# A causal-attention sandwich layer on eight cores: causal masks made by GpSimd, projections of blocks 2 to 4 in two pieces, copies on VectorE, a half-unit shift on ScalarE, a narrow state update

## The chip, the cores and the metric

One Trainium2 chip, eight cores. Each core runs the same program on its own window of the input and writes its own 512 tokens; no core talks to another. The metric is the time of the slowest core in microseconds (us), the median of several runs. Per core there are TensorE (PE, with its weight loads PEld), VectorE (DVE), ScalarE (ACT), GpSimd (POOL) and SyncE (SP, which issues all DMAs here).

## What is computed

Batch 2, 2048 tokens, 256 channels, 16 heads of 16. Everything is float32.

```
h = layernorm(x)
q, k = split(h @ W_attn); v = h                       # heads of 16
y  = softmax(causal(q k^T / 4)) v
e  = v[1:] - y[:-1]
qa = -leaky_relu(-q[1:] / 4, 0.02); ka = sigmoid(0.02 * (h @ W_k2)[:-1] / 4)
y2 = tril(qa ka^T) e                                  # linear attention, one token later
x  = x + layernorm((y + y2) @ W_proj)
x  = x + layernorm(ffn(layernorm(x)))                 # gated FFN, 768 hidden, int weights
```

## The kernel before, in words

A core holds a window of 2048 tokens that ends with its own 512, and it works through it in four blocks of 512 queries. Softmax attention is needed for every block, since `e` needs `y` of all earlier tokens; the linear attention is kept as a running state (`run`) and is written out only for the core's own block.

A block is cut into groups of four heads: group q handles block q // 4, heads 4 (q % 4) onwards. The last block is cut into two stretches of 256 queries, so there are 20 groups (0 to 19). A group is a row of **units**, one unit per 128 keys (two chunks of keys per unit in the last two stretches): 4, 8, 12, 7 and 8 units for the five stretches. The last four units of a group in the first three blocks lie on the diagonal: unit u covers 512, 384, 256 and 128 queries there, and 512 elsewhere. In the last two stretches only the last unit lies on the diagonal.

One unit on TensorE is: `scores(q, u, 0)` (two heads), `values` of the unit two before, `scores(q, u, 1)` (two more heads), and then the **steps** that a table gives to this unit. ScalarE makes an exp of each half of the scores (`exp`, L555). The first half of a unit's scores waits for the first exp of the unit before, the second half for the second one. On the diagonal VectorE puts zeros over later keys (`mask`, L760: a minimum with a tile `causal`); `values` of that unit waits for it.

The order of all engines hangs on `schedule()` (L95): a list of (unit, step, arguments), the same list for every engine, each of which carries out its own share of each step. The steps that matter here, n being the block: L is the layernorm of the next block on VectorE; X transposes half of it on TensorE and ScalarE copies it to `xt`; S is one of four projections of 128 channels to q or k (two matmuls of 512 columns, L1044), which ScalarE turns into a high part (L580) and VectorE into a low part (L663) and a largest magnitude (L645); F is half of the projection to `ka` (L1052), of which ScalarE takes an exp or sigmoid (L593), GpSimd adds 1 (L481), step R on VectorE takes the reciprocal (L905) and GpSimd zeroes the tokens before the sequence (L493); B checks a bound on the scores; T transposes a group's result (`o_t`, which `o_evac` copies out of PSUM on VectorE in unit 2 of the next group); after it GpSimd computes `e` (L502); G adds a group's part to the state and M is the same for the own block (L1071); K and V store `ka` and `qa` in parts; A, Y, P, E, N, U, D, Z are the own block's linear attention, output projection and FFN. U(n, m) makes one sixth of the hidden layer: TensorE (L1117), ScalarE exp (L605), four passes on VectorE (L866 to L872).

All steps but L, R, V, E and Z use one of two PSUM banks `aux`, in turn. A step's matmuls wait until the step before last in the list (the one that used the same bank) has been read: `at_least(pe, read[b], use - 1)`.

SP issues all loads and stores in one order, each behind its own wait. The diff leaves that order alone; only the load of `causal` goes. A path for scores that pass a bound (`maxima`) is in the program and is not entered with these inputs.

## Time and profile before

| | us |
|---|---|
| median of 3 runs | 431.29 (430.91 to 432.61) |
| the profiled execution | 435.24 |
| its slowest core (4), first to last instruction | 433.3 |
| the other seven cores | 425.0 to 429.1 |

| engine, core 4 | busy us | share of the span |
|---|---|---|
| TensorE matmuls | 386.0 | 89% |
| ScalarE | 303.5 | 70% |
| VectorE | 226.3 | 52% |
| GpSimd | 60.8 | 14% |

The chain of work that ended last gives 65% of the span to TensorE, 12% to ScalarE and 12% to VectorE. Busy shares are averages over stretches with different limits. Matmuls overlap one another, so the mean of one is longer than the distance to the next; where the text needs what a step costs, it goes by that distance or by the busy time of the group.

### The profile page before, as it was taken

The page shows a single profiled execution, that of the slowest core. Times are in us where ns is not written, and L with a number is a line of the kernel's source. Part 1 is how long each engine was busy: PE and PEld are TensorE (multiplying, and loading weights), DVE is VectorE, ACT ScalarE, POOL GpSimd, SP SyncE. Part 2 cuts the span into 40 slices and gives each one's busy share as a digit, 9 for nine tenths or more (in the row PEclk, how much of TensorE's full clock was granted, in tenths as well). Part 3 has the DMA queues.
Part 4 walks back from the last instruction along what each step waited for, and adds up shares of the span by engine and source line. Part 5 has one row for each costly group of instructions (what it writes and reads, how often), then busy time and mean ns, then how long its engine had stood idle before and what let it go on. Part 6 is the DMA issues. An engine that isn't in the chain of part 4 may idle for free.

```text
span 433.3 us, 8980 instructions; the slowest of 8 cores (425.0 to 433.3 us)
## 1 busy us (share of the span) xinstructions
PE 386.0 (89%) x3490; PEld 168.7 (39%) x3490; DVE 226.3 (52%) x597; ACT 303.5 (70%) x372; POOL 60.8 (14%) x74
## 2 busy tenths in 40 slices
PE   7777999798989989899998989999999997997982
PEld 2333344222325323233332234554455543545452
DVE  3566376586562496443554223323326687754645
ACT  1136467769776898778989899889886895492041
POOL 6004022220102031000410011010000012100010
PEclk9788899989999999999999999999999998999998
DMA  6678324302180002303303262420100000000000
GB/s 152 112 223 205 113 68 130 88 2 73 44 226 14 13 26 75 104 7 85 86 2 110 80 154 74 129 45 6 40 8 2 8 2 8 2 26 2 0 2 28
DMA packets 35557, 27.85 MB, mean 64 GB/s; under 512 B 10913, under 2 KB 34722, under 8 KB 35490
## 3 DMA queue, kind: packets, MB, share of 16 engines
q1 hardware_dynamic: 35506, 27.19, 23.3%
q8 instruction: 30, 0.49, 0.5%
q14 instruction: 21, 0.17, 0.2%
HBM read 16.69 MB, written 10.49 MB: 63 GB/s over the span
## 4 chain that ended last, share of the span: by engine, by line
PE 65%; ACT 12%; DVE 12%; issue 9%; DMA 2%; DVEq 0%; ACTq 0%; SPq 0%
PE o_ps L989 22%; PE s_ps L972 14%; ACT probs L555 9%; PE aux_ps L1044 8%; PE aux_ps L1052 4%; PE aux_ps L1071 4%; PE s_ps L1184 2%; PE aux_ps L1062 2%; DMA x_block<-in_x 2%; PE aux_ps L1117 2%; PE aux_ps L1126 1%; DVE e_padded L868 1%; PE aux_ps L1094 1%; DVE probs L760 1%; PE aux_ps L1099 1%
## 5 line engine op out<-in xcount | busy, mean ns | idle before, releaser
L555 ACT ACTIVATE probs<-s_ps 128x1024 f32<-128x1024 f32 (+3 forms) x312 | 272.3, 929 | 45.1 <-PE s_ps L972 43.1
L989 PE MATMUL o_ps<-probs,v_and_one 128*32 128x256 f32 (+3 forms) x1728 | 152.0, 449 | 4.0 <-DVE probs L760 2.6
L972 PE MATMUL s_ps<-q_stack,k_stack 52*128 52x256 f16 (+3 forms) x864 | 112.2, 308 | 13.6 <-ACT probs L555 12.4
L972 PEld LDWEIGHTS s_ps<-q_stack,k_stack 52*128 52x128 f16 x864 | 33.1, 93 | 137.6 <-ACT probs L555 96.8
L760 DVE TENSOR_TENSOR probs<-probs,causal 128x256 f32<-128x256 f32 x128 | 54.5, 462 | 24.9 <-ACT probs L555 24.4
L989 PEld LDWEIGHTS o_ps<-probs,v_and_one 128*32 128x32 f32 x1728 | 41.1, 109 | 46.8 <-issue 32.3
L502 POOL TENSOR_TENSOR e_padded<-v_next,y_padded 128x256 f32<-128x256 f32 (+1 forms) x20 | 12.9, 643 | 197.8 <-DVE y_padded L775 181.9
L1044 PE MATMUL aux_ps<-xn_t,w_all 128*128 128x512 f32 x64 | 36.3, 699 | 0.5 <-ACT xn_t L573 0.5
L580 ACT ACTIVATE parts_sb<-aux_ps,part_scale 128x512 f16<-128x512 f32 x16 | 11.0, 688 | 21.2 <-PE aux_ps L1044 21.2
L663 DVE SCALAR_TENSOR_TENSOR parts_sb<-aux_ps,part_scale,parts_sb 128x512 f16<-128x512 f32 x16 | 12.0, 750 | 26.4 <-ACT parts_sb L580 26.2
L905 DVE RECIPROCAL ka_exp<-ka_exp 128x256 f32<-128x256 f32 x12 | 20.3, 1725 | 4.5 <-issue 4.5
L493 POOL TENSOR_SCALAR ka_tokens<-ka_exp,valid 128x256 f32<-128x256 f32 x16 | 14.9, 934 | 49.2 <-DVE ka_exp L905 29.9
L751 DVE COPY o_t<-o_ps 128x512 f32<-128x512 f32 (+1 forms) x20 | 11.6, 578 | 15.3 <-PE o_ps L989 11.3
L1071 PE MATMUL aux_ps<-e_padded,ka_tokens 128*128 128x64 f32 x128 | 18.4, 282 | 0.0
L1044 PEld LDWEIGHTS aux_ps<-xn_t,w_all 128*128 128x128 f32 x64 | 12.4, 214 | 14.1 <-issue 12.5
L1071 PEld LDWEIGHTS aux_ps<-e_padded,ka_tokens 128*128 128x128 f32 x128 | 15.9, 191 | 3.6 <-issue 3.2
L1052 PE MATMUL aux_ps<-w_all,xn_t 128*128 128x256 f32 x64 | 17.2, 418 | 0.0
L918 DVE SCALAR_TENSOR_TENSOR local_products<-aux_ps,qa_unscale,before 128x512 f32<-128x512 f32 x16 | 12.0, 748 | 9.9 <-PE aux_ps L1085 9.6
L481 POOL TENSOR_SCALAR ka_exp<-ka_exp 128x512 f32<-128x512 f32 x6 | 9.2, 1534 | 53.4 <-ACT ka_exp L593 53.4
L1062 PE MATMUL aux_ps<-ident_f,o_t 128*128 128x128 f32 x64 | 11.2, 287 | 5.4 <-DVE o_t L751 5.4
L597 ACT CAST x1n_t_hi<-aux_ps 128x512 f16<-128x512 f32 x2 | 1.2, 582 | 20.7 <-PE aux_ps L1109 20.7
L767 DVE TENSOR_SCALAR inv_sum<-aux_ps 128x16 f32<-128x16 f32 (+1 forms) x20 | 3.4, 168 | 20.7 <-PE aux_ps L1062 20.5
(130 smaller groups left out, 335.2 us busy)
## 6 DMA issues: line engine op xcount, KB each, us to landing
parts_dram<-parts_sb SPq DMA_DIRECT2D x20, 256.0 KB, 2.2
k_stack<-parts_dram SPq DMA_DIRECT2D x16, 192.0 KB, 3.5
q_stack<-parts_dram SPq DMA_DIRECT2D x16, 192.0 KB, 3.7
parts_dram<-parts_sb SPq DMA_DIRECT2D x20, 128.0 KB, 1.9
x_block<-in_x SPq DMA_DIRECT2D x4, 512.0 KB, 7.2
xn_dram<-xn_block SPq DMA_DIRECT2D x4, 512.0 KB, 5.0
v_next<-xn_dram SPq DMA_DIRECT2D x12, 128.0 KB, 2.7
ka_stack<-parts_dram SPq DMA_DIRECT2D x4, 192.0 KB, 3.6
```

Source lines behind the costliest of these rows:

```text
L493: nc.gpsimd.tensor_scalar(kan[:, n % 2, i], kex[:, i], valid[:, tile:tile + 1], None, ALU.mult).then_inc(kan_ready, 1)
L502: nc.gpsimd.tensor_tensor(e[:, 0:k, :, 0:D], vnext[:, q % 2, 0:k].rearrange("p i (j d) -> p i j d", d=D), y[:, 0:k, :, 0:D], ALU.subtract) ...
L555: nc.scalar.activation(pr[:, unit % PRING, half, :, t0:t1], s_ps[:, 2 * half:2 * half + 2, t0:t1], ACT.Exp, scale=exp_scale).then_inc(prob ...
L663: last = nc.vector.scalar_tensor_tensor(hi_lo[:, s, 1], src, scale, hi_lo[:, s, 0], ALU.mult, ALU.subtract).then_inc(lo_ready, 1)
L760: nc.vector.tensor_tensor(tile, tile, causal[:].unsqueeze(1).to_broadcast([P, 2, P]), ALU.min).then_inc(masked, 1)
L905: nc.vector.reciprocal(kex[:, i], kex[:, i]).then_inc(inverse_ready, 1)
L972: last = nc.tensor.matmul(s_ps[:, 2 * half + odd, at + t0:at + LEN[q]], ks[of, pair, chunk * P:(chunk + 1) * P], qs[of, pair, OFF[q] + t0: ...
L989: last = nc.tensor.matmul(o_ps[PAD * j:PAD * (j + 1), q % 2, t0:LEN[q]], va[:, chunk, v0:v0 + PAD], pr[:, unit % PRING, j // 2, j % 2, at ...
L1044: last = nc.tensor.matmul(bank, w[:, k, c0:c0 + P], xt[:, k], start=(k == 0), stop=(k == KT - 1))
L1052: last = nc.tensor.matmul(bank[:, i * C:(i + 1) * C], xt[:, k, tok], w[:, k, 0:C], start=(k == 0), stop=(k == KT - 1))
L1062: last = nc.tensor.transpose(bank[:, i * P:(i + 1) * P], ot[:, i * P:(i + 1) * P], idf[:])
L1071: last = nc.tensor.matmul(bank[:, r * CG:(r + 1) * CG], kan[:, n % 2, c0 + c, m * P:(m + 1) * P], e[:, c, :, 0:D], start=(c == 0), stop=(c ...
```

## The change

1. **Masks.** VectorE's minimum with `causal` goes, with the tile and its load. GpSimd does `affine_select` in place on `probs`, two heads of 128 keys by 128 queries at a time, as the first thing it does in the unit.
2. **Two pieces.** For blocks 2 to 4 (n = 1, 2, 3) the first matmul of each S is a step of its own, `s`, one unit earlier, and the first half of each F is `f`. The bank is opened by the first piece and handed over by the second. The table is written anew; among other things F of a block moves to the first group of that block, and R of block 2 moves from units 0 to 3 of group 4 to units 4 to 7.
3. **Copies.** For those blocks VectorE, not ScalarE, copies the transposed input (X) and makes the high parts of S and K; GpSimd makes those of V.
4. **ScalarE's other steps** (F, N, U) come after the first exp of the next unit, no longer after the second exp of their own.
5. **Narrow state update.** G and M load 64 of the 128 channels as weights and write 64 partitions; the state is kept as two half tiles.

```diff
-    add(q + 2, [(s, "S", (2, s)) for s in range(4)])
-    add(q + 3, [(0, "F", (2, 0)), (1, "F", (2, 1)), (2, "B", (2,))])
+    add(q + 2, [(0, "S", (2, 0)), (1, "s", (2, 1)), (2, "S", (2, 1)), (4, "s", (2, 2)), (5, "S", (2, 2)), (7, "s", (2, 3))])
+    add(q + 3, [(0, "S", (2, 3)), (4, "B", (2,))])
...
+        def half_of(q):
+
+            return slice(q % 2 * CG, (q % 2 + 1) * CG)
...
-                for dst, name in ((causal, "causal"), (idb, "ident_bf"), (idh, "ident_h"), (later_t, "later_t"), (before, "before"), (own, "own"), (valid, "valid")):
+                for dst, name in ((idb, "ident_bf"), (idh, "ident_h"), (later_t, "later_t"), (before, "before"), (own, "own"), (valid, "valid")):
...
+                def mask(q, u):
+                    unit = FIRST[q] + u
+                    for half in range(2):
+                        pool.wait_ge(probs_ready, 2 * unit + half + 1)
+                        for at, chunk in chunks_of(q, u):
+                            t0 = at + first_query(q, chunk)
+                            tile = pr[:, unit % PRING, half, :, t0:t0 + P]
+                            nc.gpsimd.affine_select(tile, tile, [[0, 2], [1, P]], ALU.is_ge, fill=no_weight, base=0, channel_multiplier=-1).then_inc(masked, 1)
+
+                def high_of_qa(m):
+
+                    pool.wait_ge(lo_ready, 4 * NQ + 2 * m + 1)
+                    pool.wait_ge(qa_ready, m + 1)
+                    pool.wait_ge(stored[2 * m + Q], 2 * 16 * NQ)
+                    nc.gpsimd.tensor_scalar(hi_lo[:, 2 * m + Q, 0], qat[:, m], scale_of(Q), None, ALU.mult).then_inc(hi_ready, 1)
...
                         nc.scalar.activation(pr[:, unit % PRING, half, :, t0:t1], s_ps[:, 2 * half:2 * half + 2, t0:t1], ACT.Exp, scale=exp_scale).then_inc(probs_ready, 1)
+                        if half == 0 and unit:
+                            steps(unit - 1)
...
                     for u in range(UNITS[q]):
                         exp(q, u)
-                        steps(FIRST[q] + u)
+                steps(ALL - 1)
                 steps(ALL)
...
-                    dve.wait_ge(hi_ready, i + 1)
+                    scale = KA_UNIT if name == "K" else scale_of(s % 2)
+                    if n and name != "V":
+                        dve.wait_ge(stored[s], 2 * 16 * n)
+                        nc.vector.tensor_scalar(hi_lo[:, s, 0], src, scale, None, ALU.mult).then_inc(hi_ready, 1)
...
+                    elif name == "X" and args[0]:
+                        bank, done, use = taken(name, *args)
+                        nc.vector.tensor_copy(xt[:, args[1]], bank).then_inc(done, 1)
...
-                        nc.vector.tensor_tensor(run[:, g], run[:, g], bank[:, 0:CG], ALU.add).then_inc(done, 1)
+                        nc.vector.tensor_tensor(run[half_of(q), g], run[half_of(q), g], bank[half_of(q), 0:CG], ALU.add).then_inc(done, 1)
...
-                                last = nc.tensor.matmul(bank[:, r * CG:(r + 1) * CG], kan[:, n % 2, c0 + c, m * P:(m + 1) * P], e[:, c, :, 0:D],
-                                                        start=(c == 0), stop=(c == chunks - 1))
+                                last = nc.tensor.matmul(bank[half_of(q), r * CG:(r + 1) * CG], kan[:, n % 2, c0 + c, q % NG * CG:(q % NG + 1) * CG], e[:, c, :, 0:D],
+                                                        start=(c == 0), stop=(c == chunks - 1), tile_position=(0, q % 2 * CG), skip_group_check=True)
```

The table decides more than its lines tell, so here is what stands on the engines at three places. On TensorE, at the start of group 6 (projections of block 3, n = 2), in the kernel before; `o_ps` is `values`, `s_ps` are scores, `aux_ps` from `w_all` is S:

```order
L972 MATMUL s_ps<-q_stack,k_stack 128x512 x2
L1044 MATMUL aux_ps<-xn_t,w_all 128x512 x2
L972 MATMUL s_ps<-q_stack,k_stack 128x512 x2
L989 MATMUL o_ps<-probs,v_and_one 32x128 x4
L972 MATMUL s_ps<-q_stack,k_stack 128x512 x2
L1044 MATMUL aux_ps<-xn_t,w_all 128x512 x2
L972 MATMUL s_ps<-q_stack,k_stack 128x512 x2
L989 MATMUL o_ps<-probs,v_and_one 32x512 x4
L972 MATMUL s_ps<-q_stack,k_stack 128x512 x2
L1044 MATMUL aux_ps<-xn_t,w_all 128x512 x2
```

and in the changed kernel:

```order
L1055 MATMUL aux_ps<-xn_t,w_all 128x512
L997 MATMUL s_ps<-q_stack,k_stack 128x512 x2
L1014 MATMUL o_ps<-probs,v_and_one 32x256 x4
L997 MATMUL s_ps<-q_stack,k_stack 128x512 x2
L1055 MATMUL aux_ps<-xn_t,w_all 128x512
L997 MATMUL s_ps<-q_stack,k_stack 128x512 x2
L1014 MATMUL o_ps<-probs,v_and_one 32x128 x4
L997 MATMUL s_ps<-q_stack,k_stack 128x512 x2
L1055 MATMUL aux_ps<-xn_t,w_all 128x512
L997 MATMUL s_ps<-q_stack,k_stack 128x512 x2
```

Each unit now carries one projection matmul instead of two.

On GpSimd, in group 4, the first of block 2 (`ka_exp` is step F's share, `ka_tokens` step R's, `e_padded` follows T), before:

```order
L481 TENSOR_SCALAR ka_exp<-ka_exp 128x512
L502 TENSOR_TENSOR e_padded<-v_next,y_padded 128x16x16
L481 TENSOR_SCALAR ka_exp<-ka_exp 128x512
L502 TENSOR_TENSOR e_padded<-v_next,y_padded 128x16x16 x2
L493 TENSOR_SCALAR ka_tokens<-ka_exp,valid 128x256 x4
```

and changed:

```order
L507 AFFINE_SELECT probs<-probs 128x2x128 x2
L486 TENSOR_SCALAR ka_exp<-ka_exp 128x512
L498 TENSOR_SCALAR ka_tokens<-ka_exp,valid 128x256
L507 AFFINE_SELECT probs<-probs 128x2x128 x2
L498 TENSOR_SCALAR ka_tokens<-ka_exp,valid 128x256
L507 AFFINE_SELECT probs<-probs 128x2x128 x2
L498 TENSOR_SCALAR ka_tokens<-ka_exp,valid 128x256
L507 AFFINE_SELECT probs<-probs 128x2x128 x2
L498 TENSOR_SCALAR ka_tokens<-ka_exp,valid 128x256
```

The masks of units 4 to 7 stand between the four products of step R, and those of units 5 to 7 behind the second `ka_exp`.

On ScalarE, where groups 17 and 18 meet (`x1n_t_hi` is step N, `y_padded` and `e_padded` are step U of m = 0 to 2), before:

```order
L555 ACTIVATE probs<-s_ps 128x1024 x88
L597 CAST x1n_t_hi<-aux_ps 128x512
L555 ACTIVATE probs<-s_ps 128x1024 x2
L605 ACTIVATE y_padded<-aux_ps 128x256
L555 ACTIVATE probs<-s_ps 128x1024 x2
```

and changed:

```order
L585 ACTIVATE probs<-s_ps 128x1024 x89
L626 CAST x1n_t_hi<-aux_ps 128x512
L585 ACTIVATE probs<-s_ps 128x1024 x2
L634 ACTIVATE y_padded<-aux_ps 128x256
L585 ACTIVATE probs<-s_ps 128x1024 x2
```

Each step stands one exp later.

## Rows read from the trace of the kernel before

**Rows 1.** Cores: span and mean granted TensorE clock.

```profile
core 4: 433.3 us, clock 0.968
```

**Rows 2.** Stretches: length; busy PE, PEld, DVE, ACT, POOL; clock; DMA; GB/s.

```profile
35.80:76.80 41.00, 37.44 (x249) 15.40 (x248) 24.54 (x58) 27.38 (x42) 8.82 (x9) 0.92 0.45 123
76.80:150.60 73.80, 67.33 (x495) 24.32 (x494) 41.19 (x99) 56.52 (x73) 11.71 (x12) 0.98 0.24 65
150.60:249.80 99.20, 92.17 (x684) 29.70 (x680) 50.53 (x106) 88.41 (x109) 14.30 (x15) 1.00 0.22 64
...
346.40:378.70 32.30, 28.64 (x331) 15.71 (x332) 25.71 (x44) 21.44 (x26) 6.92 (x13) 0.95 0.02 4
```

**Rows 3.** Groups by line and form: count, busy us, mean ns, idle before.

```profile
L555 ACT ACTIVATE probs<-s_ps 128x1024 f32<-128x1024 f32 x240 | 232.6, 1027 | 31.8 <-PE s_ps L972 30.5
...
L989 PEld LDWEIGHTS o_ps<-probs,v_and_one 128*32 128x32 f32 x1728 | 41.1, 109 | 46.8 <-issue 32.3 <-ACT probs L555 2.9
...
L1071 PE MATMUL aux_ps<-e_padded,ka_tokens 128*128 128x64 f32 x128 | 18.4, 282 | 0.0
...
L1071 PEld LDWEIGHTS aux_ps<-e_padded,ka_tokens 128*128 128x128 f32 x128 | 15.9, 191 | 3.6 <-issue 3.2
...
L663 DVE SCALAR_TENSOR_TENSOR parts_sb<-aux_ps,part_scale,parts_sb 128x512 f16<-128x512 f32 x16 | 12.0, 750 | 26.4 <-ACT parts_sb L580 26.2
```

**Rows 4.** Timeline of PE: start, us, count, idle before and its releaser.

```profile
86.94 0.63 PE L1062 MATMUL aux_ps<-ident_f,o_t 128*128 128x128 f32 x4 [2.81 <-DVE o_t L751]
...
90.10 1.85 PE L989 MATMUL o_ps<-probs,v_and_one 128*32 128x512 f32 x8
...
112.42 1.98 PE L1044 MATMUL aux_ps<-xn_t,w_all 128*128 128x512 f32 x4
...
117.57 1.06 PE L989 MATMUL o_ps<-probs,v_and_one 128*32 128x512 f32 x8
...
129.40 1.07 PE L989 MATMUL o_ps<-probs,v_and_one 128*32 128x512 f32 x8 [0.80 <-DVE probs L760]
...
160.95 0.39 PE L972 MATMUL s_ps<-q_stack,k_stack 52*128 52x512 f16 x2 [0.50 <-ACT probs L555]
...
182.75 0.63 PE L1062 MATMUL aux_ps<-ident_f,o_t 128*128 128x128 f32 x4 [1.08 <-DVE o_t L751]
```

**Rows 5.** Timeline of DVE ahead of the wait at 86.94.

```profile
82.76 3.37 DVE L905 RECIPROCAL ka_exp<-ka_exp 128x256 f32<-128x256 f32 x2 [3.73 <-issue]
```

**Rows 6.** Timeline of ACT in group 6, and from group 13's last unit on.

```profile
114.44 0.69 ACT L580 ACTIVATE parts_sb<-aux_ps,part_scale 128x512 f16<-128x512 f32 x1 [0.80 <-PE aux_ps L1044]
...
278.23 11.50 ACT L555 ACTIVATE probs<-s_ps 128x1024 f32<-128x1024 f32 x12 [0.30 <-PE s_ps L972]
```

**Rows 7.** Groups on GpSimd, by line and form: count, busy us, mean ns.

```profile
L493 POOL TENSOR_SCALAR ka_tokens<-ka_exp,valid 128x256 f32<-128x256 f32 x16 | 14.9, 934 | 49.2 <-DVE ka_exp L905 29.9 <-ACT ka_exp L593 19.3
...
L481 POOL TENSOR_SCALAR ka_exp<-ka_exp 128x512 f32<-128x512 f32 x6 | 9.2, 1534 | 53.4 <-ACT ka_exp L593 53.4
...
L513 POOL TENSOR_TENSOR half_hidden_lo<-w_int,ka_tokens 128x256 f16<-128x256 f32 x9 | 6.1, 682 | 23.5 <-ACT ka_tokens L562 23.1
...
L511 POOL CAST ka_tokens<-w_int 128x256 f16<-128x256 f32 x6 | 2.4, 398 | 31.1 <-DVEq L874 31.1
```

**Rows 8.** Timeline of DVE at the masks of group 13.

```profile
279.12 1.42 DVE L760 TENSOR_TENSOR probs<-probs,causal 128x256 f32<-128x256 f32 x4
```

**Rows 9.** Timeline of PE at the masked values of group 13.

```profile
280.69 0.86 PE L989 MATMUL o_ps<-probs,v_and_one 128*32 128x256 f32 x16
```

**Rows 10.** Timeline of ACT at step U of m = 3, group 18.

```profile
361.32 0.39 ACT L605 ACTIVATE e_padded<-aux_ps 128x256 f32<-128x256 f32 x1 [0.77 <-PE aux_ps L1117]
361.65 1.02 ACT L555 ACTIVATE probs<-s_ps 128x1024 f32<-128x1024 f32 x1
```

**Rows 11.** Timeline of DVE, last pass of that step U.

```profile
364.39 0.42 DVE L872 SCALAR_TENSOR_TENSOR w_int<-aux_ps,e_padded 128x256 f32<-128x256 f32 x1
```

**Rows 12.** Timeline of PE, step U of m = 4, same bank.

```profile
364.87 0.40 PE L1117 MATMUL aux_ps<-x1n_t_hi,w_gate_sb 128*128 128x256 f16 x1 [1.57 <-DVE w_int L872]
```

More of the change, by code:

```diff
@@ L334, in own_place_free @@
         def own_place_free(engine):
-            step_up(engine, "B", OWN)
+            step_up(engine, "F", OWN, 1)
             engine.wait_ge(kan_ready, TPB * NQ)
@@ L525, in _ @@
                 nc.gpsimd.memset(gm[:], 0.0).then_inc(pads, 1)
+                pool.wait_ge(pads, 6)
+                nc.gpsimd.memset(run[:], 0.0).then_inc(pads, 1)
+                no_weight = pool.to_reg(0.0)
                 for unit in range(-1, ALL + 1):
+                    q = max([p for p in range(GROUPS) if FIRST[p] <= unit], default=0)
+                    if 0 <= unit < ALL and PACK[q] * (unit - FIRST[q]) >= DIAG[q]:
+                        mask(q, unit - FIRST[q])
                     if unit in CONVERT:
```

118 lines of the change are left out of this document (58 added, 60 removed).

## The prediction, made before the changed kernel ran

> **What bounds the kernel now.** The cores and spans come first: core 4 is the slowest and sets the time [rows 1]. Then the busy time by stretch [rows 2]: blocks 1, 2, 3 of queries (groups 0 to 3, 4 to 7, 8 to 11) and, in the own block, the stretch with step U. TensorE is busy 91 to 93% of the first three, but ScalarE has 88.4 of 99.2 us in block 3, so neither can be taken alone. A plain unit of 512 queries is 1.64 us on TensorE (two halves of scores at 0.39 and `values` at 1.06 [rows 4], each less an overlap of some 0.07 with its neighbour) and two exps of 1.03 on ScalarE [rows 3], which in a row come at about 0.96 (11.50 for twelve [rows 6]), 1.93 together: ScalarE sets it, and TensorE waits, in the pattern of 160.95 [rows 4]. A unit with S or F is 1.64 + 1.92 = 3.56 on TensorE (1.98 less the overlap, at 112.42 [rows 4]), and there ScalarE waits for the projection [rows 6]. The two kinds alternate, and each engine loses in the units of the other. That is what the two pieces address.
>
> TensorE is idle 3.6, 6.5 and 7.0 us in the three blocks, 17.1 in all [rows 2]. Three waits with other causes stand out: 2.81 and 1.08 for `o_t`, 0.80 for a mask [rows 4].
>
> **The change, part by part.** The sum is made against the profiled execution, 435.24, which lies 3.95 above the median of 431.29; the difference is then taken off the median.
>
> *Waits that go.* The 2.81 us at 86.94 come from step R: VectorE makes two reciprocals, 3.37 us, before it copies `o_t` [rows 5]. The new table puts R into units 4 to 7, behind that copy. After this wait the clock is at its lower level for some 4 us: `values` takes 1.85 where 1.06 is usual [rows 4]. Two such steps, 1.6 us in all, go with it. The 1.08 at 182.75 is a chain of S on VectorE ahead of `o_t`, now spread; the 0.80 at 129.40 is a mask that VectorE was late with. Together -6.3 us. Late next are the masks on GpSimd, below.
>
> *Two pieces, copies off ScalarE.* Of the 17.1 us of idle time 12.4 are then left, the many short waits for exps. Full-width units in blocks 2 and 3 without a TensorE step number 21 of 48 before and 12 after, from the two tables. Nine fewer at 0.3 (1.93 less 1.64) to 0.5 (at 160.95 [rows 4]) are 2.7 to 4.5 us; I take 3.6, and 0.6 for ScalarE's two copies of X in block 1, which stood between exps. -4.2 us. The moved matmuls cost what they did. VectorE's new passes (some 0.7 us each, as its low part [rows 3]) lie beside TensorE's, with one exception: S of block 2 now ends in unit 9 and its check B reads the result in unit 10. High part, low part, largest magnitude and products are 2.9 us, TensorE gets there after 2.0: +0.9 us.
>
> *Narrow state update.* 128 matmul records take 18.4 us, 0.144 each, though 64 columns move in each [rows 3], so the weight load sets the distance. A load of 128 columns lasts 191 ns and one of 32 columns 109 ns [rows 3]: 82 ns for 96 columns, 55 ns for 64. 128 x 0.055 = 7.0 us at most, and zero if something else sets the distance. Part of it lies in units where the exps bound; I take 6.1. -6.1 us. The page "TensorE: Matmul & The Clock Gate" of the Trainium skill (LDWEIGHTS) has the load's time as columns / 1.2 in ns, so 53 ns less for 64 columns. The slope of the two rows agrees with it, the time itself does not (109 ns for 32 columns), so by the page the same 6.1 come out.
>
> *Masks on GpSimd.* No row shows `affine_select`. Its price M per 128x256 piece is bounded by a cast of that size, 0.40, and by a product with a per-partition operand, 0.93; the addition of a constant is 1.53 for twice the size, 0.77 [rows 7]. I take 0.55, between the cast and the subtraction at 0.68 [rows 7], since it reads one tile and decides per element. The masks have two units of time before `values` needs them, and mostly this hides them. Where not: (a) Group 4. There the masks of units 5 to 7 queue behind the second `ka_exp` of F (1.5 us) and one product of step R each (0.93) [rows 7], in units that shrink to 1.4 and 1.1 us of TensorE work. F's exp on ScalarE ends 1.4 us into unit 5; 1.5 + 0.93 + 2M later mask 5 is ready, at 5.0, while TensorE is there at 3.65; masks 6 and 7 are late by 0.8 and 0.85 more. +3.0 us, and 0.5 for the clock. (b) Groups 2 and 3, where every unit is masked and a group has 5.8 us of TensorE work: GpSimd needs 8M, and 0.8 for `e` as the subtraction of [rows 7] and a little more, = 5.2. +0.3 us. (c) The own block: four pieces after the last unit. VectorE ended them at 280.54 and `values` began at 280.69 [rows 8, 9]. The second exp of that unit is the first of the twelve from 278.23 and ends at 279.2 [rows 6]; GpSimd ends at 279.3 + 2M = 280.4. Nothing at this M. Sum +3.8 us.
>
> *ScalarE's half-unit shift.* This helps nobody in the stretch with U and costs there. The exp of U at m = 3 began at 361.32, at once after its matmuls; in the new order the exp at 361.65 goes first, and it ends at 362.67 [rows 10]: 1.35 later. VectorE's four passes end at 364.81 [rows 11], and only then may U of m = 4 use the bank: TensorE already waits 1.57 us for it [rows 12]. So the shift adds its full 1.35 there. In the same way I get 1.0 at step N, 1.2 over m = 0 to 2 (two banks share that delay), 1.0 from m = 4 to the A behind it and 1.2 at D. +5.8 us, queued behind it the scores, so ScalarE too. Each of the five is at most the 1.35 of one exp and at least nothing; with only the two that stand behind a wait already in the trace it would be 2.5 us.
>
> Sum: -6.3 - 4.2 + 0.9 - 6.1 + 3.8 + 5.8 = -6.1. Against the profiled execution 429.1, against the median **425.2 us**.
>
> **Rivals.** *Cheap masks, cheap shift*: M at 0.40 saves 1.0 us of (a) and 0.3 of (b), the shift costs 3 rather than 5.8: -10.2, 421 us. The gap between 0.40 and 0.93 leaves room for it; the three U waits in the trace speak against. *Weight load does not set the distance*: the 0.144 is then a cost per record, and 64 columns change nothing: -6.1 + 6.1 = 0, 431.3 us. For it speaks that `values` and G switch the shape of the array back and forth; against it the equal slopes above. *Masks bind* (the other side): if M is 0.78 or more, GpSimd needs 8M + 0.8 = 7.0 us per group in groups 2 and 3 and is the bound there; at 0.93 it is 8.2 against some 6.3 (1.9 x 2 = 3.8 us), the masks of group 4 cost 2.2 more, and in the own block each of eight groups waits 0.7 and D's stretch 1.5, 7 us in all. That is +13 on the sum, 438 us; it turns slower than before from about M = 0.78, which is where the constant addition stands [rows 7]. The page "GPSIMD Engine Reference" of the Trainium skill (Engine selection) says elementwise work on a tile belongs on VectorE, with GpSimd about twice as slow for two inputs and near line rate for one. Its first half is this rival, its second half the forecast. *The order does not move*: ruled out by the rows of order shown.
>
> **How the numbers follow.** Forecast 0.46 (its own range 421 to 430), cheap masks and shift 0.20, weight load 0.14, masks bind 0.15, something else 0.05. A measurement here tells 0.5% from no change, 2.2 us. Faster than 429.1: the forecast but for its upper end, 0.42, and the cheap case, 0.20: 0.62. Within: 0.14 + 0.04 + 0.02 = 0.20. Slower: 0.15 and 0.03 of the rest, 0.18. The range leaves out half of the binding case and the end of the cheap one: 417.5 to 435.
>
> **What would show it.** The masks: mean of the `affine_select` group, and waits of `values` on it, in group 4 above all. The state update: 128 records at some 9 to 11 us busy, PEld below 191 ns. The pieces: waits of TensorE on exps in blocks 2 and 3 down from 12.4 to some 8 us; block 2 about 3 to 4 us shorter, block 3 about 2. The shift: the stretch from N to D some 5 us longer than its 32.3, with waits of about 3 us before U of m = 4. Wrong would be a clock that stays at its lower level in group 4 for longer, or a stretch of U that is not longer at all.

## The result, and the profile after

| | us | ratio to before |
|---|---|---|
| kernel before, beside it | 431.94 (430.67 to 434.52) | |
| changed kernel | 434.62 | 1.0046, 95% interval 1.0027 to 1.0066 |
| profiled execution of the changed kernel | 435.1 | |

The forecast was 425.2, faster. The changed kernel is slower by half a per cent, 2.0 us by the ratio. Its time lies inside the range, 417.5 to 435.0, at its upper end, but it moved the other way than forecast; that it fell inside is luck, as the sum below shows.

The cores of the profiled execution, slowest and fastest (span, granted TensorE clock):

```profile
core 1: 433.4 us, clock 0.963
...
core 5: 426.0 us, clock 0.984
```

Where the time went is best seen by stretch, from the first scores of a group to the first scores of the next. These are medians over the eight cores, taken from their timelines of TensorE; one core's start or one slow matmul phase then counts little. (The recorded expectations below count some groups from the second half of their first scores, so that up to 1.4 us stand in the neighbouring group there; the sum of two neighbours is the same.)

| groups | before | changed | difference |
|---|---|---|---|
| 0 to 3 (block 1) | 40.5 | 35.6 | -4.9 |
| 4 to 7 (block 2) | 73.3 | 71.6 | -1.7 |
| 8 to 11 (block 3) | 99.1 | 103.0 | +3.9 |
| 12 to 15 | 59.9 | 58.5 | -1.4 |
| 16 and 17 | 38.2 | 37.9 | -0.3 |
| 18 | 25.7 | 30.8 | +5.1 |
| 19 to the end | 59.4 | 60.7 | +1.3 |
| sum of the rows | 396.1 | 398.1 | +2.0 |

One thing moves time between the rows without costing any: the new table takes F of block 2 (two steps of 1.92, 3.8 us of TensorE) out of block 1 (groups 1 and 2) and puts it into group 4, and F of block 3 out of group 7 into group 8. So block 1 gained only some 1.1 us of its 4.9, and block 3, which takes in 3.8 us of work, shows no gain of its own: 99.1 + 3.8 = 102.9, measured 103.0. The forecast of a block 3 about 2 us shorter had left this out; even allowing for it, the 2 us of gain in block 3's own work are missing.

TensorE's idle time, by what ended it, says what was exchanged for what (medians over the cores, from the first scores on). Waits for exps fell from 14.7 to 10.3 us and waits for `o_t` from 5.5 to 2.0. Waits for masks rose from 2.6 to 4.9, for `w_int` (step U) from 3.1 to 6.7, for the input of N and X (`x1n_t_lo`, `xn_block`) from 2.8 to 5.7. All idle time together went from 39.0 to 41.2, and the time that TensorE spent at its lower clock from 15.5 to 22.7.

The stretches of [rows 2] in the changed kernel (same columns):

```profile
66.87:141.13 74.26, 68.31 (x496) 22.46 (x496) 30.59 (x71) 53.99 (x67) 23.77 (x45) 0.95 0.25 65
141.13:246.28 105.15, 99.97 (x699) 31.10 (x696) 43.86 (x81) 85.31 (x101) 33.14 (x52) 0.95 0.20 60
341.20:378.60 37.40, 28.46 (x329) 15.19 (x328) 22.75 (x36) 21.04 (x26) 9.55 (x21) 0.95 0.01 3
```

These stretches are of the slowest core of each kernel. VectorE and ScalarE have less to do in blocks 2 and 3, as meant. The clock is the surprise: 0.95 where [rows 2] have 0.98 and 1.00. The last stretch, N to D, is 37.4 against 32.3 us, the five microseconds forecast.

The groups that the prediction named (count, busy us, mean ns, idle before):

```profile
L507 POOL TENSOR_SCALAR_AFFINE_SELECT probs<-probs 128x256 f32<-128x256 f32 x128 | 50.5, 407 | 103.7 <-ACT probs L585 102.8
...
L1107 PE MATMUL aux_ps<-e_padded,ka_tokens 128*64 128x64 f32 x128 | 12.1, 235 | 0.0
...
L1107 PEld LDWEIGHTS aux_ps<-e_padded,ka_tokens 128*64 128x64 f32 x128 | 9.3, 142 | 4.8 <-issue 4.6
```

A mask costs 0.407 us on GpSimd, the cheap end of the bounds (0.40 to 0.93), and as much as VectorE took ([rows 8], 1.42 for four, queued). The state update fell from 18.4 to 12.1 us, its weight load from 191 to 142 ns.

The timeline of TensorE shows the waits that are left, and what follows them (the first row is the wait of check B of block 2):

```profile
58.68 0.24 PE L1093 MATMUL aux_ps<-head_of_channel,peak_prod 128*1 128x8 f32 x4 [0.91 <-DVE peak_prod L711]
...
84.48 0.85 PE L1014 MATMUL o_ps<-probs,v_and_one 128*32 128x384 f32 x8 [1.34 <-POOL probs L507]
...
100.18 1.06 PE L1014 MATMUL o_ps<-probs,v_and_one 128*32 128x512 f32 x8 [2.38 <-POOL probs L507]
...
102.77 1.51 PE L1014 MATMUL o_ps<-probs,v_and_one 128*32 128x384 f32 x8
...
104.43 2.08 PE L1055 MATMUL aux_ps<-xn_t,w_all 128*128 128x512 f32 x2
...
166.48 1.09 PE L1084 MATMUL aux_ps<-ident_f,xn_block 128*128 128x128 f32 x4 [2.16 <-DVE xn_block L666]
...
174.86 1.75 PE L1014 MATMUL o_ps<-probs,v_and_one 128*32 128x512 f32 x8
176.54 0.39 PE L997 MATMUL s_ps<-q_stack,k_stack 52*128 52x512 f16 x2
...
363.26 0.28 PE L1153 MATMUL aux_ps<-x1n_t_hi,w_gate_sb 128*128 128x256 f16 x1 [2.92 <-DVE w_int L896]
```

The wait at 84.48 was forecast (1.35). Those at 100.18 and 166.48 were not. Behind the first a piece of S takes 2.08 in place of 1.12; behind the second everything runs at half speed for ten microseconds, until 176.54. On core 5 the same wait stands ahead of the same matmuls, and there the clock stayed at its upper level:

```profile
163.82 0.63 PE L1084 MATMUL aux_ps<-ident_f,xn_block 128*128 128x128 f32 x4 [2.16 <-DVE xn_block L666]
...
169.56 0.39 PE L997 MATMUL s_ps<-q_stack,k_stack 52*128 52x512 f16 x2
```

The work takes 5.74 us there, against 10.06 on core 1. So the 2.16 us of waiting cost 6.5 on core 1 and no more than themselves on core 5; all eight cores have this wait, and groups 8 and 9 together take from 54.7 us (core 5) to 59.0 and 59.1 (cores 1 and 4). What decides how long the clock of a core stays low after the same wait is not shown. The time of a kernel is that of its slowest core, so it goes with the unlucky ones. In the fence of core 1 the last row is the wait of U of m = 4 for its bank: 1.57 in [rows 12], 2.92 now, which is the 1.35 added that the prediction had.

Why the masks at 100.18 are late can be read from three other queues. GpSimd:

```profile
98.59 0.72 POOL L523 TENSOR_TENSOR e_padded<-v_next,y_padded 128x256 f32<-128x256 f32 x1 [10.10 <-DVE xn_t L922]
99.27 1.48 POOL L507 TENSOR_SCALAR_AFFINE_SELECT probs<-probs 128x256 f32<-128x256 f32 x4
```

VectorE at the layernorm's last pass:

```profile
91.13 1.37 DVE L666 TENSOR_SCALAR xn_block<-x_block,mv 128x256 f32<-128x256 f32 x4
```

and SP's queue (DMAs when they are issued):

```profile
92.53 0.38 SPq L360 DMA_DIRECT2D xn_dram<-xn_block  x1
96.19 0.91 SPq L407 DMA_DIRECT2D v_next<-xn_dram  x2
```

`e` of group 4 needs `y`, there since 94.2, and `v_next`. That is loaded from `xn_dram` only after the normalised block has been stored, and the store waits for the layernorm's last pass, which ends at 92.5. So `e` starts at 98.59, and four masks stand behind it, the first of which could have run at about 97. In the kernel before `e` waited for the same load, until 107.71, with no mask behind it on GpSimd, and G, which needs `e`, came at 109.17 without a wait:

```profile
107.71 0.73 POOL L502 TENSOR_TENSOR e_padded<-v_next,y_padded 128x256 f32<-128x256 f32 x1 [15.93 <-DMA v_next<-xn_dram]
```

The name in brackets at 98.59 (VectorE's `xn_t`) is the last thing that happened to end before, not what `e` waited for.

### The profile page after: what moved, and what is told of

The parts are those of the page before. It is cut to its first block, busy times and chain, and to the rows that moved or that the text cites. A ratio compares the mean times of both kernels' runs of the same rounds, so it can differ in the third digit from the quotient of the medians.

```text
span 433.4 us, 8986 instructions; the slowest of 8 cores (426.0 to 433.4 us)
## 1 busy us (share of the span) xinstructions
PE 385.5 (89%) x3490; PEld 160.3 (37%) x3490; DVE 190.9 (44%) x489; ACT 292.8 (68%) x350; POOL 113.0 (26%) x205
## 3 DMA queue, kind: packets, MB, share of 16 engines
q1 hardware_dynamic: 35362, 27.12, 23.2%
## 4 chain that ended last, share of the span: by engine, by line
PE 69%; DVE 10%; ACT 9%; issue 8%; POOL 2%; DVEq 0%; ACTq 0%; POOLq 0%
PE o_ps L1014 22%; PE s_ps L997 16%; PE aux_ps L1055 8%; ACT probs L585 7%; PE aux_ps L1064 4%; PE s_ps L1169 2%; PE s_ps L1220 2%; PE aux_ps L1098 2%; PE aux_ps L1107 2%; PE aux_ps L1153 2%; PE aux_ps L1162 1%; DVE e_padded L892 1%; DVE y_padded L892 1%; PE aux_ps L1084 1%; PE aux_ps L1130 1%
## 5 line engine op out<-in xcount | busy, mean ns | idle before, releaser
L997 PE MATMUL s_ps<-q_stack,k_stack 52*128 52x256 f16 (+3 forms) x864 | 114.8, 311 | 10.9 <-ACT probs L585 9.3
L507 POOL TENSOR_SCALAR_AFFINE_SELECT probs<-probs 128x256 f32<-128x256 f32 x128 | 50.5, 407 | 103.7 <-ACT probs L585 102.8
L523 POOL TENSOR_TENSOR e_padded<-v_next,y_padded 128x256 f32<-128x256 f32 (+1 forms) x20 | 12.4, 619 | 104.9 <-DVE y_padded L798 94.8
L1055 PE MATMUL aux_ps<-xn_t,w_all 128*128 128x512 f32 x64 | 37.4, 682 | 0.0
L688 DVE TENSOR_SCALAR parts_sb<-aux_ps,part_scale 128x512 f16<-128x512 f32 x12 | 9.0, 751 | 43.7 <-PE aux_ps L1055 43.7
L1064 PE MATMUL aux_ps<-w_all,xn_t 128*128 128x256 f32 x64 | 19.0, 432 | 0.6 <-ACT ka_exp L622 0.6
L1064 PEld LDWEIGHTS aux_ps<-w_all,xn_t 128*128 128x128 f32 x64 | 12.3, 207 | 5.0 <-issue 2.3
L1055 PEld LDWEIGHTS aux_ps<-xn_t,w_all 128*128 128x128 f32 x64 | 10.5, 199 | 8.2 <-issue 5.8
L1169 PE MATMUL s_ps<-probs 128*128 128x512 bf16 x34 | 10.4, 482 | 3.1 <-DVE probs L963 3.1
L1153 PE MATMUL aux_ps<-x1n_t_hi,w_gate_sb 128*128 128x256 f16 x24 | 6.0, 276 | 7.9 <-DVE w_int L896 4.9
```

The lines of the kernel that those rows point to most:

```text
L507: nc.gpsimd.affine_select(tile, tile, [[0, 2], [1, P]], ALU.is_ge, fill=no_weight, base=0, channel_multiplier=-1).then_inc(masked, 1)
L523: nc.gpsimd.tensor_tensor(e[:, 0:k, :, 0:D], vnext[:, q % 2, 0:k].rearrange("p i (j d) -> p i j d", d=D), y[:, 0:k, :, 0:D], ALU.subtract) ...
L997: last = nc.tensor.matmul(s_ps[:, 2 * half + odd, at + t0:at + LEN[q]], ks[of, pair, chunk * P:(chunk + 1) * P], qs[of, pair, OFF[q] + t0: ...
L1055: last = nc.tensor.matmul(bank, w[:, k, c0:c0 + P], xt[:, k], start=(k == 0), stop=(k == KT - 1), skip_group_check=True)
L1064: last = nc.tensor.matmul(bank[:, i * C:(i + 1) * C], xt[:, k, tok], w[:, k, 0:C], start=(k == 0), stop=(k == KT - 1), skip_group_check=True)
L1153: last = nc.tensor.matmul(bank[:, half * HALF:(half + 1) * HALF], wt[:, k, m * P:(m + 1) * P], part[:, k], start=(k == 0 and part is xh), ...
```

## The experiments

Each kernel was timed beside the kernel before. Kernels are compared by these ratios; 0.001 is 0.43 us, and the difference of two of these kernels is good to about 1.5 to 2.5 us.

**1. The half-unit shift undone**

```diff
                         nc.scalar.activation(pr[...], s_ps[...], ACT.Exp, scale=exp_scale).then_inc(probs_ready, 1)
-                        if half == 0 and unit:
-                            steps(unit - 1)
...
                         exp(q, u)
-                steps(ALL - 1)
+                        steps(FIRST[q] + u)
```

> The changed kernel with one part undone: ScalarE makes its steps (F, N, U) after the second exp of their own unit again, as before. Theory: in the changed kernel the stretch from the start of group 18 to that of group 19 takes 30.6 to 30.9 us on three cores against 25.7 before on two of them, and TensorE waits 4.9 us for `w_int` ahead of U; the shift is the whole of it, so the stretch falls back to about 25.7 and the time to 429.5, 5 us below the changed kernel. My sum had 5.8 for the shift, N to D. Rival: the masks and the new order of VectorE are the cause in that stretch, or the shift is worth as much elsewhere (F's exps later let scores go first): then the stretch or the time stays within 1 us of the changed kernel's 434.6.

Measured: 422.76 us, ratio 0.9766 (0.9725 to 0.9806). Against the changed kernel's 1.0046 that is 12 us, more than twice what I expected. Group 18 falls from 30.8 to 26.3 and the end from 60.7 to 59.5, as expected. The rest is in groups where I had expected nothing: group 4 from 18.5 to 17.5, 8 from 26.9 to 25.2, 9 from 29.8 to 27.9, 10 from 24.4 to 23.9. TensorE at the transposes that waited 2.16 us:

```profile
164.55 0.63 PE L1082 MATMUL aux_ps<-ident_f,xn_block 128*128 128x128 f32 x4 [0.76 <-DVE xn_block L664]
```

They wait 0.76, and at 0.63 the clock is at its upper level; so it is on all eight cores. F's exp, one exp earlier, sets off a chain, which the next experiment bears out: GpSimd's addition of 1, R's reciprocals, the layernorm behind them on VectorE, the transposes.

**2. The shift for F alone**

The step list is split: F after the first exp of the next unit, N and U after the second exp of their own.

```diff
+                        if half == 0 and unit:
+                            steps(unit - 1, late=True)
...
+                        steps(FIRST[q] + u, late=False)
...
-                        if name in BANKLESS:
+                        if name in BANKLESS or late not in (None, name == "F"):
```

> The changed kernel in which ScalarE shifts F alone by half a unit and makes N and U after the second exp of their own unit. It splits the 10 to 12 us that the whole shift costs. Theory: two mechanisms. N and U behind one exp more: group 18 falls from 30.8 to 26.8 us and the last group from 60.7 to 59.6, 5 us. F's exp later, so GpSimd's addition, R, the layernorm of block 4 and its transposes later: groups 8 and 9 stay at 26.0 and 30.7, 4 of the 5 other us stay. Time 5 us below the changed kernel, 429.5. Rival: the cost in groups 8 and 9 is not F's (but noise between cores or the clock's own doing): then groups 8 and 9 fall with N and U, and the time is that of the kernel without shift, 423.

Measured: 428.94 us, ratio 0.9905 (0.9867 to 0.9943), 6.1 below the changed kernel. Groups 8 and 9 stay at 26.8 and 29.3, group 18 is 26.3, the end 59.5. So N and U behind one exp more cost about 6 us, and F the other 6. The rival is out. By the rows of the table, which are medians over the cores, F's share is only 3.1 us (390.2 against 387.1). The slowest core, which sets the time, takes 59.1 us in groups 8 and 9, where six others take 56.1 or 56.2: the clock behind the wait accounts for most of the rest.

**3. The layernorm of block 4 earlier**

```diff
-    add(q, [(8, "L", (3, 0)), (9, "L", (3, 1)), (10, "L", (3, 2)), (11, "X", (3, 0))])
+    add(q, [(0, "L", (3, 0)), (1, "L", (3, 1)), (2, "L", (3, 2)), (11, "X", (3, 0))])
```

> The changed kernel with one table entry moved: the layernorm of block 4 (step L, n = 3) in units 0 to 2 of group 8 in place of units 8 to 10; its transposes X stay in unit 11 and the next. Theory: in the changed kernel L comes behind the four reciprocals of R and ends 2.16 us after TensorE wants to transpose, at 166.48, and TensorE's clock is at its lower level from there to 176.5 (scores 0.61 for 0.39): 2.16 of wait and 4.4 of slow matmuls, worked out from the durations at either level. Both go: group 8 from 26.4 to about 24, group 9 from 32.6 to about 28.5, the time 6 us below the changed kernel, 428.5. Rival: the clock falls in that stretch whatever is done, or the wait moves to R or to `o_t` behind L in units 0 to 2: then at most 2 us are gained, 432.5 or more.

Measured: 428.28 us, ratio 0.9899 (0.9865 to 0.9934), 6.3 below. TensorE no longer waits at the transposes, and the first piece of S behind them takes its 1.12:

```profile
164.95 0.66 PE L1084 MATMUL aux_ps<-ident_f,xn_block 128*128 128x128 f32 x4
...
168.34 1.12 PE L1055 MATMUL aux_ps<-xn_t,w_all 128*128 128x512 f32 x2
```

Without the wait ahead the clock does not fall there, on any of the eight cores. Groups 8 and 9 are 24.6 and 27.9, 52.5 together on each core. Runs 1 and 3 take away the same loss from two ends, and their gains don't add.

**4. `e` two units later on GpSimd**

```diff
-                    for name, args in steps_after(unit):
+                    late = [step for step in steps_after(unit - 2) if step[0] == "T" and NG <= step[1][0] < OWN_Q]
+                    here = [step for step in steps_after(unit) if not (step[0] == "T" and NG <= step[1][0] < OWN_Q)]
+                    for name, args in late + here:
```

> The changed kernel with one order changed on GpSimd alone: `e` of groups 4 to 11 is made two units later, behind two more masks, so that no mask queues behind its wait for `v_next`. Nothing moves on VectorE or in the DMA queue. Theory (the queue on GpSimd is the cause): the wait of 2.38 us at 100.18 goes, G waits at most 0.5 us for `e`, 4 us less, 430.5. If instead VectorE's layernorm is what is late there, nothing changes: 434.6. If `e` two units later makes TensorE wait at G in every group, it is slower, up to 437.

Measured: 431.50 us, ratio 0.9974 (0.9945 to 1.0004), 3.1 below. Group 5 falls from 20.0 to 16.5. The `values` that waited 2.38 us, and `e` behind the masks on GpSimd:

```profile
99.10 1.06 PE L1016 MATMUL o_ps<-probs,v_and_one 128*32 128x512 f32 x8
```

```profile
99.29 0.41 POOL L507 TENSOR_SCALAR_AFFINE_SELECT probs<-probs 128x256 f32<-128x256 f32 x1 [0.80 <-DMA v_next<-xn_dram]
99.67 0.73 POOL L523 TENSOR_TENSOR e_padded<-v_next,y_padded 128x256 f32<-128x256 f32 x1
```

No order changed on VectorE or in the DMA queue, so it was the queue on GpSimd. The later groups did not need it, and there it costs: group 7 rises from 14.4 to 15.0, group 10 from 24.4 to 25.9. In groups 8 and 10 G now waits 1.9 and 1.7 us for `e`, where I had expected 0.5 at most. The 3.1 us are therefore a net figure. The wait in group 8 stands ahead of the transposes and takes most of theirs (0.76 is left), so group 9 falls too, from 29.8 to 27.9.

**5. The layernorm of block 3 earlier**

```diff
-    add(q + 1, [(i, "L", (2, i)) for i in range(3)] + [(4, "X", (2, 0)), (5, "X", (2, 1)), (7, "s", (2, 0))])
+    add(q, [(i, "L", (2, i)) for i in range(3)])
+    add(q + 1, [(4, "X", (2, 0)), (5, "X", (2, 1)), (7, "s", (2, 0))])
```

> The changed kernel with one table entry moved: the layernorm of block 3 (step L, n = 2) in units 0 to 2 of group 4 in place of group 5. Theory: in the changed kernel `values` at 100.18 waits 2.38 us for masks that stand on GpSimd behind `e`, and `e` waits for its load of `v_next`, which stands behind the store of the normalised block, which stands behind L. With L 20 us earlier `e` runs as soon as VectorE has `y`, the masks are in time, and the clock does not fall (it is at its lower level from 101.5 to 106.5, another 2.5 us): group 5 from 19.8 to about 15, the time some 4.9 below the changed kernel, 430. Rival: VectorE with L in units 0 to 2 of group 4 is late with `o_t` or with R, and the gain is given back there: within 1.5 us of 434.6.

Measured: 433.89 us, ratio 1.0023 (0.9991 to 1.0054). The rival holds: group 5 falls from 20.0 to 16.4, and group 4 rises from 18.5 to 21.8. The layernorm now stands on VectorE ahead of the addition that frees TensorE's bank:

```profile
75.01 1.49 PE L1065 MATMUL aux_ps<-w_all,xn_t 128*128 128x256 f32 x4 [1.73 <-DVE state L805]
```

and here too matmuls behind the wait are slow (1.49 where 1.13 is usual). The same wait was bought elsewhere.

**6. Whole projections**

```diff
-                    if name == "s":
-                        projection(bank, *args, [0])
-                        return
-                    if name == "f":
-                        tokens(bank, *args, [0])
-                        return
+                    if name in "sf":
+                        return
...
-                        last = projection(bank, *args, range(KT) if args[0] == 0 else [1])
+                        last = projection(bank, *args, range(KT))
...
-                        last = tokens(bank, *args, range(2) if args[0] == 0 else [1])
+                        last = tokens(bank, *args, range(2))
```

> The changed kernel with whole projections: both matmuls (or both halves) of S and F of blocks 2 to 4 at the place of the second piece, nothing else moved. Theory by my forecast: the two pieces are worth 3.6 us, so 438 here. Rival, from the changed kernel's trace: a pair of pieces takes 2 x 1.06 where a whole step takes 1.92, 0.2 more, in 18 pairs 3.6 us of TensorE time; with TensorE as the bound the pieces gain nothing net: 434 to 435.

Measured: 430.85 us, ratio 0.9978 (0.9955 to 1.0001), 2.9 below the changed kernel. Both expectations are too high: the two pieces are a loss. A whole S here (core 1), and one piece in the changed kernel, each with the scores behind it:

```profile
104.50 1.98 PE L1055 MATMUL aux_ps<-xn_t,w_all 128*128 128x512 f32 x4
106.42 0.39 PE L997 MATMUL s_ps<-q_stack,k_stack 52*128 52x512 f16 x2
```

```profile
176.86 1.12 PE L1055 MATMUL aux_ps<-xn_t,w_all 128*128 128x512 f32 x2
177.92 0.39 PE L997 MATMUL s_ps<-q_stack,k_stack 52*128 52x512 f16 x2
```

1.92 against twice 1.06: every extra step on TensorE takes 0.20 us beside its matmuls, 18 pairs, 3.6 us. What the pieces save is read from the group of scores, at the end of the row (waits for exps), whole and changed:

```profile
L997 PE MATMUL s_ps<-q_stack,k_stack 52*128 52x256 f16 (+3 forms) x864 | 112.5, 310 | 13.4 <-ACT probs L585 11.8 <-DMA q_stack<-parts_dram 0.4
```

```profile
L997 PE MATMUL s_ps<-q_stack,k_stack 52*128 52x256 f16 (+3 forms) x864 | 114.8, 311 | 10.9 <-ACT probs L585 9.3 <-DMA q_stack<-parts_dram 0.5
```

2.5 us. Lost 3.6, saved 2.5: 1.1 net by the traces, 2.5 by the sum of the stretches (398.1 against 395.6), 2.9 by the ratios, good to 1.3.

**7. The masks on VectorE again**

`mask` and the tile `causal` are put back as before, at the end of the unit on VectorE; GpSimd's is taken out.

> The changed kernel with the masks on VectorE again (the minimum with `causal`, at the end of the unit), all else as changed. Theory: GpSimd's masks cost 2.2 us in group 4 (waits of 1.34, 0.40, 0.45) and 2.4 plus slow matmuls in group 5; VectorE's would queue behind the reciprocals of R (1.7 us each in units 4 to 7 of groups 4, 8 and 10) and behind the layernorm, 10 us of work in 8 us of units in group 4, so they cost as much or more there: 435 to 439 against the changed kernel's 434.6. Rival: the move of the masks is what made the change slower; then this gives 430 or less.

Measured: 442.74 us, ratio 1.0284 (1.0247 to 1.0321), 10 us above the changed kernel. The direction is that of the theory, the size larger. Beside group 4 (waits of 0.80 and 1.09, the latter below), the masks of group 8 stand between the passes of the late layernorm (both rows of core 1):

```profile
91.84 0.42 PE L1013 MATMUL o_ps<-probs,v_and_one 128*32 128x128 f32 x8 [1.09 <-DVE probs L780]
...
166.48 0.85 PE L1013 MATMUL o_ps<-probs,v_and_one 128*32 128x384 f32 x8 [1.59 <-DVE probs L780]
```

Block 3 takes 107.8 us there, against 103.0, and block 1 39.8, against 35.6, which the theory had not named. In this table GpSimd is the place for the masks.

**8. The narrow state update alone, on the kernel before**

```diff
-                                last = nc.tensor.matmul(bank[:, r * CG:(r + 1) * CG], kan[:, n % 2, c0 + c, m * P:(m + 1) * P], e[:, c, :, 0:D],
-                                                        start=(c == 0), stop=(c == chunks - 1))
+                                last = nc.tensor.matmul(bank[half_of(q), r * CG:(r + 1) * CG], kan[:, n % 2, c0 + c, q % NG * CG:(q % NG + 1) * CG], e[:, c, :, 0:D],
+                                                        start=(c == 0), stop=(c == chunks - 1), tile_position=(0, q % 2 * CG), skip_group_check=True)
```

> The kernel before with the narrow state update alone (64 channels as weights, 64 partitions out, state in two half tiles). Theory: the distance of the 128 records is set by the weight load; 0.144 becomes 0.095 each, 6.3 us of TensorE busy time less as in the changed kernel, and since TensorE sets the pace in most units where G stands, 5 to 6.1 us less time: ratio 0.986 to 0.988, some 426. Rival: half of those units are bound by ScalarE's exps, so that no more than 3 us come out: ratio 0.993 or more.

Measured: 427.02 us, ratio 0.9906 (0.9872 to 0.9939), 4 us faster, between the two. Its group of matmuls:

```profile
L1078 PE MATMUL aux_ps<-e_padded,ka_tokens 128*64 128x64 f32 x128 | 11.7, 230 | 0.0
```

By stretch the gain is regular: each of groups 5 to 11 is 0.4 us shorter (15.6 to 15.2, 21.4 to 21.0, 17.1 to 16.7, 22.4 to 22.0, and so on), each of 13 to 16 is 0.3 shorter. The rows of the table sum to 5.8 less (390.3), the ratio says 2.6 to 5.5. That some of it does not come through, or that the sum of medians is too kind, these runs don't tell apart.

**9. The masks on GpSimd alone, on the kernel before**

The kernel before with `mask` moved to GpSimd as in the diff ahead, and no other part.

> The kernel before with its masks on GpSimd (`affine_select`) and nothing else changed: old table, old steps. Theory: the gain of the masks on GpSimd in the changed kernel (8 us against VectorE's) belongs to the new table, in which R and the layernorm share units with masks. In the old table VectorE was late with masks by 0.8 us at one place; on GpSimd the masks of group 5 queue behind `e` and its load of `v_next` here too, 2 to 5 us with the clock. So 0 to 4 us slower than before, 433. Rival: GpSimd is the better place in any table: 3 us faster or more, 428.

Measured: 430.32 us, ratio 0.9936 (0.9908 to 0.9963), 2.8 us faster: neither the slowdown expected nor quite the rival's 3 or more. The groups show two effects. Group 6 rises from 21.4 to 23.2: a mask behind `e` makes `values` wait 1.13 us, the theory's mechanism one group later. On five of the eight cores slow matmuls follow, and the group takes 23.2 to 23.4; on the other three it takes 21.8. Group 4 falls from 18.9 to 14.4, though step R is where it was. The reason is not what a mask costs, as group 4's own masks come four units later. VectorE's two reciprocals, in this kernel:

```profile
73.68 3.36 DVE L909 RECIPROCAL ka_exp<-ka_exp 128x256 f32<-128x256 f32 x2 [0.77 <-issue]
```

In [rows 5] the same instructions have 3.73 us of "issue" idle ahead of them. On all eight cores of the kernel before it is 3.5 to 4.3 us, and group 4 grows with it: 18.3 us on the core with 3.47, 19.4 on the one with 4.27. Experiment 8 kept the pause (2.7 to 4.2) and kept group 4 long (18.5). In this kernel the long one stands at group 8 (3.62), where nobody waits. Groups 4, 8 and 12 begin behind a jump, past the code of `maxima` that is not entered. What the DMA engines moved for instructions in core 4 of the kernel before, from 79.0 to 82.8, while VectorE stood still:

```profile
q8 instruction: 1, 0.02, 2.0%
q14 instruction: 1, 0.01, 0.5%
```

In the short pause of this kernel, 70.0 to 73.7, no such row appears; in its long one both do. Over this kernel, the one before and that of experiment 8, every long pause at group 4 or 8, on all 24 cores, holds a packet of q14, mostly one of q8 too, and 23 of the 24 short ones hold neither. So the long pause goes with a load of code behind a jump; that the load is its cause, and the number of instructions what places it, is argued, not shown. The page "Advanced Engine Details and Errata" of the Trainium skill (ISA Cache) has every engine but TensorE keep its instructions in two cache lines of 256, which fits a jump that sometimes needs a load; how many instructions lay between was not counted here.

**10 to 12. Versions that put these together**

The first: the shift undone, the layernorm of block 4 early, `e` of groups 4 to 11 two units later.

> The changed kernel with three changes together: ScalarE's steps unshifted, block 4's layernorm in units 0 to 2 of group 8, and GpSimd's `e` of groups 4 to 11 two units later. Theory: the last two were worth 6.3 and 3.1 us alone; without the shift the transposes at the start of group 9 no longer wait, so of the 6.3 some 0.6 to 1 is left, and group 5 falls from 18.8 to 15.3: 422.8 less 4 = 418.8. Rival: with the other waits gone the exps bind and less than 2 us come out: 421 or more.

Measured: 419.28 us, ratio 0.9722 (0.9688 to 0.9757). The median is 3.5 us below that of the first experiment, near the 4 expected; by the ratios it is 1.9, good to 2.3, which would be the rival's. Group 5 is 16.5.

The second: `e` later for group 4 alone, and whole projections.

> The kernel with the three mends (steps unshifted, block 4's layernorm early, `e` two units later), but `e` later for group 4 alone, and with whole projections at the place of the second piece. Theory: a step on TensorE carries a fixed share of 0.20 us (two pieces 2 x 1.06, one whole 1.92), 18 pairs, 3.6 us; the mended kernel is bound by TensorE, so 2 to 3.6 come out; and `e` in time for groups 7 and 10 gives 0.6 and 0.5. So 3 to 4.5 below the mended kernel's 419.3: 415.5. Rival: with whole steps the exps bind again in the plain units and eat the gain: 418.5 to 419.

Measured: 417.22 us, ratio 0.9626 (0.9584 to 0.9668). By the ratios 4.1 us are gained, within the 3 to 4.5 expected; by the medians it is 2.1 (the kernel before took 431.51 beside the first version and 433.32 beside this one). With 2.3 us of uncertainty these runs don't decide between the expectation and its rival. Block 2 came to 66.7 from 67.8, block 3 to 97.9 from 99.0; waits for exps rose to 12.2 us from 9.9. This is the fastest kernel of the study, 3.7% faster than the kernel before.

The third adds to it the four products of R of block 2 in units 0 to 3 of group 5 on GpSimd.

> The kernel with the mends and whole projections, and besides GpSimd's four products of step R of block 2 made four units later, in units 0 to 3 of group 5, so that the masks of group 4 stand behind no product. Theory: the three waits of `values` on masks in group 4 (0.43, 0.40, 0.45) and the wait of 0.53 for an exp behind them go: group 4 from 18.9 to 17.1 us, the time 1.3 to 1.8 below the 417.2 of the kernel without this, 415.6; a ratio to the kernel before of 0.959 or 0.960. Rival: the second `ka_exp` (1.5 us), which stays ahead of those masks, is what makes them late, and the exps bind next: group 4 stays above 18.4.

Measured: 418.68 us, ratio 0.9685 (0.9646 to 0.9724), no gain. The three waits on masks ahead of group 5 are gone, and group 5 takes the time back: G now waits 1.64 us for `e`, which starts at 99.79, and groups 4 and 5 together take 33.1 us, against 33.0:

```profile
100.62 0.65 PE L1105 MATMUL aux_ps<-e_padded,ka_tokens 128*64 128x64 f32 x8 [1.64 <-issue]
```

When `v_next` arrives is set by a chain of its own (reciprocals, layernorm, store, load). What TensorE gains ahead of that, it waits for there.

## Why the prediction was wrong

The forecast failed in three of its terms. The two pieces were priced at no cost of their own; of ScalarE's shift the step F was left out; and on GpSimd `e` was listed without the load that it waits for. Point by point, in the order of its sum:

- **Waits that go, -6.3.** They went: no wait for `o_t` in groups 4 and 9, none where the mask at 129.40 was late. But the cause given for the largest was half of it. It was not R's two reciprocals alone (3.37) but those and the 3.73 us pause ahead of them, in the same row of [rows 5]; with the pause at 0.77 and the reciprocals in place (experiment 9) TensorE does not wait.
- **Two pieces and copies, -4.2.** This step failed, at the sentence "The moved matmuls cost what they did". Waits for exps fell from 12.4 us in the whole kernel to 9.3 (the scores' rows of the slowest cores), near the forecast, but a second step costs 0.20 us of its own, 18 times. So the pieces by themselves do not gain 3.6 us but cost 1 to 3. The 1.06 of `values` and the 1.98 of a whole S in [rows 4] did not show that price; a row of a single matmul pair of that shape would have.
- **B(1), +0.9.** 0.91 at 58.68, as forecast.
- **Narrow state update, -6.1.** The busy time fell by 6.3 (forecast 6.1), the weight load by 49 ns (forecast 55). The time alone fell by 4 (2.6 to 5.5). The mechanism held; the size reached the end only in part or was too high by the error of the measurement. The page "TensorE: Matmul & The Clock Gate" of the Trainium skill (LDWEIGHTS) makes the load 53 ns shorter, as the prediction worked out; the trace has 49.
- **Masks on GpSimd, +3.8.** 0.407 each, not 0.55, so group 4 waits 1.34, 0.40 and 0.45 (forecast 1.35, 0.8, 0.85). The queue on GpSimd was rightly seen as the danger, and one of its members missed: `e` of group 4 with its load. I listed `e` by its length, 0.8, and not by what it waits for. 2.38 us and the clock, 3.1 net by experiment 4. Experiment 7 says what the other side of the scale was: the masks would have cost 10 us more on VectorE in this table. The page "GPSIMD Engine Reference" of the Trainium skill (Engine selection) has elementwise work belong on VectorE, and GpSimd near line rate for one input. By its second half the 0.407 agrees (0.42 on VectorE for the same size, though the minimum there reads two tiles); the first half would have been the wrong choice here, since the queue of VectorE was the longer one.
- **The shift, +5.8.** N and U cost just that: 6.1 by experiment 2, the stretch N to D 37.4 against 32.3, the wait before U of m = 4 is 2.92, as worked out. What was missing is the third step that ScalarE makes, F. It is in the list of what moves, and I used it only for mask 5 of group 4. Its exp delays the addition, R, the layernorm of block 4 and its transposes, in a place where the new table had brought L close to X: 6.0 us more, good to 2.4.
- **The table itself.** L of block 4 moved from units 4 to 6 to units 8 to 10 with X at once behind it, in the narrow units at the diagonal. I priced no wait there. It is the same loss as F's share of the shift, seen from the other end (experiment 3, 6.3 us): on core 1 2.16 of waiting and 4.3 of half clock.

Together: -6.1 was forecast. Against it stand F's chain, +6.0; the load of `e`, +3.1; the pieces, +6.5 (from the -3.6 that the forecast gave them to the +2.9 of experiment 6); the state update, +2.0; and the cheaper masks, -1.6. That makes +9.9, where +2.0 was measured, so some 8 us of gain are not accounted for. The fastest kernel says the same from the other side: it lies 16.2 us below the kernel before, and the forecast without the shift (+5.8) and without the gain of the pieces (-3.6) would have been -8.3. No run takes out the copies on VectorE, or the rest of the new table, by itself, so where these 8 us come from stays open. They are also why the time fell inside the range: misses of both signs.

None of the rivals was this. The one on the slower side, masks that bind from 0.78 us each, was excluded by 0.407. The waits for masks did grow, by way of a DMA.

## What to carry to other kernels

When an operation moves to another engine, list what is already in that engine's queue by what each waits for, its DMAs included, and not by its length; then put the work that is ready ahead of the work that waits. When a producer is delayed by a fixed small amount, follow each of its outputs to TensorE, and look hardest where the table has just removed the slack between two steps. A piece of work cut in two paid a fixed price per piece here, and moves that take a wait away may only hand it to the next consumer of the same late transfer.

## What the hardware showed that was not expected

- A wait of 2.16 us on TensorE was followed on core 1 by 10 us at the lower clock (scores 0.61 for 0.39, `values` 1.75 for 1.07), 4.3 us lost: twice the wait. On core 5 the clock stayed up behind the same wait, and the other six lie between. With a wait of 0.76 at the same place (experiment 1) the clock stayed up on all eight cores, and without any (experiment 3) too. The 2.38 us at 100.18 cost some 2.5 us of slow matmuls on core 1.
- VectorE stood 3.5 to 4.3 us at a jump past code that is not entered, with two instruction packets moved by DMA meanwhile, and 0.73 to 0.77 us at other such jumps. In experiment 9 the long pause stood at group 8 and no longer at group 4, and group 4 was 4.5 us shorter: an edit can gain or lose that much in a place with which it has nothing to do.
- `affine_select` in place on 128x256 of float32 takes 0.407 us on GpSimd, 0.36 apart in a row; the same mask as a minimum on VectorE 0.42.
